# Stacking the attention keys by copies within SBUF instead of a turn through a DRAM scratch

**Trace summary.** One profiled execution on the slowest core, in us unless ns is written; L12 is line 12 of the kernel. 1 busy time (PEld: TensorE's weight loads), 2 busy tenths in 40 slices (PEclk: granted clock), 3 DMA queues, 4 the chain that ended last, 5 costly groups with the idle time before them and its releaser, 6 DMA issues.

```text
span 951.3 us, 35522 instructions
## 1 busy us (share of the span) xinstructions
PE 826.9 (87%) x15910; PEld 563.9 (59%) x15910; DVE 506.4 (53%) x812; ACT 493.2 (52%) x552; POOL 91.9 (10%) x70
## 2 busy tenths in 40 slices
PE   6799999999899989999999899969656669977977
PEld 2457677667577677677677576735212245456466
DVE  3765744544535535535445445247699663354564
ACT  2156677767667667677667677823300122241522
POOL 2000000000000000000000000000256420000000
PEclk9999999999999999999999999989797799997989
DMA  7588587887796895896887797301100000000001
GB/s 201 134 261 192 128 193 174 174 183 169 152 196 150 170 193 140 177 206 148 165 186 174 156 194 166 93 3 42 26 0 0 0 1 1 0 1 1 0 1 45
DMA packets 88400, 109.31 MB, mean 115 GB/s; under 512 B 10048, under 2 KB 83776, under 8 KB 88000
## 3 DMA queue, kind: packets, MB, share of 16 engines
q1 hardware_dynamic: 88256, 107.09, 50.3%
HBM read 78.20 MB, written 27.28 MB: 111 GB/s over the span
## 4 chain that ended last, share of the span: by engine, by line
PE 71%; DVE 19%; issue 6%; DMA 2%; ACT 1%; DVEq 0%; SPq 0%; ACTq 0%
PE PS L452 17%; PE PS L367 11%; PE PS L488 11%; PE PS L357 10%; DVE arena L1223 4%; PE PS L244 4%; DVE arena L1215 3%; DVE arena L377 2%; DVE arena L379 2%; PE PS L684 2%; PE PS L252 2%; DMA arena<-ctx_t 2%; PE PS L231 2%; PE PS L425 2%; PE PS L933 1%
## 5 line engine op out<-in xcount | busy, mean ns | idle before, releaser
L527 ACT ACTIVATE arena<-PS 128x1024 f32<-128x1024 f32 (+1 forms) x416 | 403.0, 1021 | 195.3 <-PE PS L488 195.1
L452 PE MATMUL PS<-arena 128*32 128x128 f32 x6656 | 234.9, 274 | 15.1 <-issue 15.1
L452 PEld LDWEIGHTS PS<-arena 128*32 128x32 f32 x6656 | 191.8, 110 | 62.0 <-issue 52.4
L415 DVE COPY arena<-PS 128x512 f32<-128x512 f32 (+1 forms) x128 | 74.1, 589 | 185.0 <-PE PS L367 185.0
L488 PE MATMUL PS<-arena 64*128 64x128 f16 (+1 forms) x3328 | 137.1, 220 | 10.2 <-issue 7.3
L488 PEld LDWEIGHTS PS<-arena 64*128 64x128 f16 (+1 forms) x3328 | 98.4, 97 | 53.4 <-issue 31.1
L377 DVE TENSOR_SCALAR arena<-PS,WA 128x512 f16<-128x512 f32 (+1 forms) x128 | 81.0, 633 | 92.2 <-PE PS L357 92.0
L367 PE MATMUL PS<-WA,arena 96*32 96x128 f32 (+1 forms) x3264 | 116.5, 277 | 7.7 <-issue 5.3
L357 PE MATMUL PS<-arena,WA 96*32 96x512 f32 (+1 forms) x1024 | 110.3, 523 | 11.2 <-DMA arena<-ctx_t 8.1
L367 PEld LDWEIGHTS PS<-WA,arena 96*32 96x32 f32 (+1 forms) x3264 | 84.3, 109 | 22.9 <-issue 7.2
L432 POOL TENSOR_TENSOR arena<-arena,WA 128x512 f16<-128x512 f32 x32 | 33.3, 1041 | 555.5 <-PE PS L452 528.6
(11 more groups left out here) (181 smaller groups left out, 702.9 us busy)
## 6 DMA issues: line engine op xcount, KB each, us to landing
arena<-k_turn SPq DMA_DIRECT2D x256, 128.0 KB, 4.1
arena<-ctx_t SPq DMA_DIRECT2D x32, 600.4 KB, 6.2
arena<-k_turn SPq DMA_DIRECT2D x128, 144.2 KB, 4.1
k_turn<-arena SPq DMA_DIRECT2D x128, 128.0 KB, 3.0
k_turn<-arena SPq DMA_DIRECT2D x64, 144.2 KB, 2.9
WB<-w_b SPq DMA_DIRECT2D x1, 3402.5 KB, 13.9
arena<-arena SPq DMA_DIRECT2D x12, 128.0 KB, 2.4
X<-x_t SPq DMA_DIRECT2D x1, 1024.0 KB, 8.8
```

The costliest lines, as they stand in the source:

```text
L415: return V.tensor_copy(v_sb[u][0:rows, 4 * g:4 * g + n, :, 0:16], ps[0:rows, bank, 0:n * P].rearrange("p (n h m) -> p n h m", n=n, h=PAIRS))
L452: mm = PE.matmul(ps[32 * c:32 * c + 32, 4 + u, r * P:(r + 1) * P], v_sb[u][0:rows, i, h, :], p_sb[buf][0:rows, h * P:(h + 1) * P], start=( ...
L527: A.activation(p_sb[P_RING[NB * u + i]][0:rows, :].rearrange("p (a n) -> p a n", a=2), ps[0:rows, 2 * par:2 * par + 2, :], ACT.Exp, scale= ...
```

**Starting point.**

- median of 3 runs: 956.04 us (954.43 to 959.81)
- the profiled execution: its own time, its span: 953.09 us, 951.3 us
- TensorE matmul busy: 826.9 us (87% of the span), 15910 instructions
- VectorE, ScalarE busy: 506.4 us (53%), 493.2 us (52%)
- chain that ended last: TensorE 71%, VectorE 19%, issue 6%, DMA 2%
- stretch 316 to 600 us (the hardware loop): TensorE busy 265.58 of 284 us, DMA engines 80% busy, 172 GB/s, granted TensorE clock 0.99
- moved by DMA in the whole span: 109.31 MB; HBM read 78.20 MB, written 27.28 MB

**Reference program.**

```python
q = (query @ Wq + bq).reshape(B, Nq, H, D).transpose(0, 2, 1, 3)
k = (key_value @ Wk + bk).reshape(B, Nkv, H, D).transpose(0, 2, 1, 3)
v = (key_value @ Wv + bv).reshape(B, Nkv, H, D).transpose(0, 2, 1, 3)
attn = jnp.einsum('bhqd,bhkd->bhqk', q, k) * scale
attn = jnp.clip(attn, -CLAMP, CLAMP)
attn = jax.nn.softmax(attn, axis=-1)
...
x = jnp.einsum('bhqk,bhkd->bqhd', attn, v).reshape(B, Nq, Cq)
return x @ Wo + bo
...
x = x + _L0_xattn_ref(_layernorm(x, axis=-1), ctx_768, ...)   # B, Nq, Nkv = 32, 64, 1601
x = x + _L0_attn_ref(_layernorm(x, axis=-1), ...)
x = x + _L0_ffn_ref(_layernorm(x, axis=-1), ...)
```

**Change tried.** The DRAM scratch and its stores are gone. `stack_keys` now copies from `k_parts` to `k_stack` within SBUF: each copy takes one half (high or low) of all 128 partitions and writes it to every fourth partition of the stack, for all four groups. So there are 12 copies in a batch (3 pieces, 2 halves, 2 copies), where there were 6 stores and 12 reads. `k_parts` has a buffer for each batch of the pair. Each row of keys has 1664 columns instead of 1601, and the arena stands first in SBUF, so that runs start at aligned addresses. The host permutes the query weights and masks to the new order of the rows; the matmuls keep their number and shapes.

```diff
-K_COPIES = 4
+K_LOADS = 4
+ROW = 13 * P
+EDGE = 32
 K_PIECES = [(0, 0, CH), (1, CH, 2 * CH), (3, 2 * CH, NKV)]
-K_STORES = 2
...
+        arena = sb("arena", [P, 14 * TOK])
+        k_parts1 = sb("k_parts1", [P, 2 * EDGE + 2 * ROW], F16)[:, 2 * EDGE:]
         WA = sb("WA", [P, WIDTHS[0]])
...
-        arena = sb("arena", [P, 14 * TOK])
...
-        used = [0]
+        used = [EDGE]
...
-        ctx_sb = [carve(NKV)[0:CKV, :] for _ in range(2)]
-
-
-        k_parts = halves(2 * NKV).rearrange("p (a k) -> p a k", a=2)
+        ctx_sb = [carve(ROW)[0:CKV, 0:NKV] for _ in range(2)]
+
+
+        k_parts = [halves(2 * ROW).rearrange("p (a k) -> p a k", a=2),
+                   k_parts1.rearrange("p (a k) -> p a k", a=2)]
         k_stack0 = used[0]
-        k_stack = [halves(4 * NKV).rearrange("p (g k) -> p g k", g=4) for _ in range(2)]
+        k_stack = [halves(4 * ROW).rearrange("p (g k) -> p g k", g=4) for _ in range(2)]
...
-        k_turn = nc.dram_tensor("k_turn", (2, 2, 2, 64, NKV), F16).ap()
...
-        k_stored = [sem("k_stored0"), sem("k_stored1"), sem("k_stored2")]
-        k_stacked = [sem("k_stacked0"), sem("k_stacked1"), sem("k_stacked2")]
+        k_stacked = [[sem("k_stacked%d%d" % (u, piece)) for piece in range(3)] for u in range(2)]
...
             if stacked is not None and c < 3:
-                dve.wait_ge(k_stored[c], stacked)
+                dve.wait_ge(k_stacked[u][c], stacked)
...
-        def store_keys(queue, u, piece):
+        def stack_keys(queue, u, piece):
+
             c, k0, k1 = K_PIECES[piece]
-
-            for half in range(2):
-                queue.dma_start(k_turn[u, half].rearrange("a p k -> p a k")[:, :, k0:k1],
-                                k_parts[64 * half:64 * half + 64, :, k0:k1]).then_inc(k_stored[piece], 16)
-
-        def stack_keys(queue, u, piece):
-            c, k0, k1 = K_PIECES[piece]
-            for half in range(2):
-                rows = k_turn[u, half].rearrange("a (x g) k -> (a x) g k", g=4)[:, :, k0:k1]
-                for c in range(2):
-                    at = 64 * half + 32 * c
-                    queue.dma_start(k_stack[u][at:at + 32, :, k0:k1], rows).then_inc(k_stacked[piece], 16)
+            for a in range(2):
+                for copy in range(2):
+                    queue.dma_start(k_stack[u][2 * copy + a::4, :, k0:k1], k_parts[u][:, a, k0:k1])\
+                        .then_inc(k_stacked[u][piece], 16)
...
             if i in (0, 4, 8):
-                pe.wait_ge(k_stacked[i // 4], 16 * K_COPIES * (b + 1))
+                pe.wait_ge(k_stacked[u][i // 4], 16 * K_LOADS * ((b - u) // 2 + 1))
...
                 for u in range(2):
-                    for piece, (c, k0, k1) in enumerate(K_PIECES):
-                        sp.wait_ge(s["turn_out"], turn(j, 4 + 4 * u + c) + 3)
-                        store_keys(nc.sync, u, piece)
                     if u == 1 and not last:
                         sp.wait_ge(s["turn_ps"], turn(j, 15) + 1)
                         load_context(2 * j + 4, 0)
-                    for piece in range(3):
-                        sp.wait_ge(k_stored[piece], 16 * K_STORES * (2 * j + 3 + u))
+                    for piece, (c, k0, k1) in enumerate(K_PIECES):
+                        sp.wait_ge(s["turn_out"], turn(j, 4 + 4 * u + c) + 3)
                         if piece == 0:
                             sp.wait_ge(s["score_ps"], NB * (2 * j + 1 + u))
                         stack_keys(nc.sync, u, piece)
```

More of the change, by code:

```diff
@@ L180, in perceiver @@
         gq_sb = small[:, 128:128 + NQ]
-        q_back = k_parts[:, 0, 0:4 * P]
+        q_back = k_parts[0][:, 0, 0:4 * P]
         row_neg = small[:, 258:259]
@@ L369, in pe_values, with dve_keys @@
             return mm
-        def dve_keys(dve, c, bank, stacked, high):
+        def dve_keys(dve, u, c, bank, stacked, high):
             k0, n = KCH[c]
-            hi, lo = k_parts[:, 0, k0:k0 + n], k_parts[:, 1, k0:k0 + n]
+            hi, lo = k_parts[u][:, 0, k0:k0 + n], k_parts[u][:, 1, k0:k0 + n]
             if stacked is not None and c < 3:
-                dve.wait_ge(k_stored[c], stacked)
+                dve.wait_ge(k_stacked[u][c], stacked)
             V.tensor_scalar(hi, ps[:, bank, 0:n], bias("x_bk"), None, ALU.add).then_inc(s["k_high"], 1)
@@ L553, in dve_turn @@
                 b = 2 * j + 2 + u
-                dve_keys(dve, c, bank, 16 * K_STORES * b, 4 * b + c + 1)
+                dve_keys(dve, u, c, bank, 16 * K_LOADS * (j + 1), 4 * b + c + 1)
             else:
@@ L756, in _ @@
                 sp.wait_ge(s["turn_out"], c + 1 + 2)
-                store_keys(nc.sync, 0, piece)
-            for piece in range(3):
-                sp.wait_ge(k_stored[piece], 16 * K_STORES)
                 stack_keys(nc.sync, 0, piece)
@@ L764, in _ @@
                 sp.wait_ge(s["turn_out"], AHEAD - 4 + c + 1 + 2)
-                store_keys(nc.sync, 1, piece)
                 if piece == 0:
@@ L768, in _ @@
                     sp.dma_start(ctx_sb[0], ctx_t[2, :, :]).then_inc(ctx_in[0], 16)
-            for piece in range(3):
-                sp.wait_ge(k_stored[piece], 2 * 16 * K_STORES)
                 stack_keys(nc.sync, 1, piece)
@@ L1144, in _ @@
                 dve.wait_ge(s["turn_ps"], i + 1)
-                dve_keys(dve, i, 6 + i % 2, None, i + 1)
+                dve_keys(dve, 0, i, 6 + i % 2, None, i + 1)
             norm_dve(dve, "norm1")
@@ L1155, in _ @@
                 dve.wait_ge(s["turn_ps"], i + 1)
-                dve_keys(dve, i - 12, 6 + i % 2, 16 * K_STORES, i - 7)
+                dve_keys(dve, 1, i - 12, 6 + i % 2, None, i - 7)
             dve.wait_ge(s["first_set"], 3)
@@ L1410 @@
     bih, bhh = f("bih").reshape(3, C), f("bhh").reshape(3, C)
-    stacked = np.stack([(np.arange(2)[:, None, None] * 64 + g * 16 + np.arange(16)[None, None, :]
-                         + np.zeros((2, 4, 16), np.int64)).reshape(P) for g in range(4)])
-    copies = np.arange(P) // 16 % 4
+    stacked = np.stack([(np.arange(2)[:, None, None] * 64 + g * 16 + np.arange(16)[None, :, None]
+                         + np.zeros((2, 16, 4), np.int64)).reshape(P) for g in range(4)])
+    copies, dims = np.arange(P) % 4, np.arange(P) // 4 % 16
     q_back = np.zeros((P, 4, P), np.float32)
@@ L1416 @@
         for row in np.flatnonzero(copies % 2 == 0):
-            q_back[row, g, row // 64 * 64 + row % 16 * 4 + g] = 1
+            q_back[row, g, row // 64 * 64 + dims[row] * 4 + g] = 1
     cols = dict({"x_bq%d" % g: i["L0_xattn_bq"][stacked[g]] for g in range(4)},
@@ L1435 @@
         head_mean=head_mean.reshape(P, -1), head_back=head_back.reshape(P, -1), head_mask=mask[turned],
-        q_back=q_back.reshape(P, -1), row_mask=mask[:16, :2][np.arange(P) % 16], bias_a=columns(BIAS_A),
+        q_back=q_back.reshape(P, -1), row_mask=mask[:16, :2][dims], bias_a=columns(BIAS_A),
         sel_num=sel_num.reshape(P, -1), sel_den=sel_den.reshape(P, -1), ident=np.eye(P, dtype=np.float32),
```

**Forecast.** TensorE was taken to bound the cross-attention; 0.7 us of DMA waits, about 2.6 us from shorter gaps and a microsecond at the start made about 4 us: 952 us, 940 to 961 us 8 times in 10.

**Effect.** Run time went down by 4.6%.

The changed kernel takes 913.31 us (median of 4 executions, 911.2 to 915.78); the kernel before, on the same chip, 957.35 us. The ratio is 0.9542, 95% interval 0.9504 to 0.958: 44 us less. The profiled execution spans 909.4 us. The range that was forecast began at 940 us.

What follows compares the result with a forecast made beforehand.

Steps and rivals of the forecast that it cites:

- Where TensorE's time would come from: Cross-attention: TensorE busy 265.58 of 284 us in the hardware loop; at most 0.7 us from DMA waits, the rest indirect.
- its unexplained stop in each iteration: Hardware loop: TensorE stands still about 2.2 us once an iteration, taken for an instruction fetch sharing DMA engines 80% busy.
- The size of that term: TensorE's gap in each loop iteration: shortened by a tenth, 0.2 us, about 2.6 us over 13 iterations.
- The reasoning behind the size: Hardware loop: a third of the key traffic goes, all to or from HBM, so the 2.2 us gap might shorten by a tenth.
- The small terms: Key copies within SBUF about 2.4 us each, at most 0.7 us from TensorE's DMA waits, a microsecond at the start.
- The microsecond at the start: Start of the kernel: a microsecond gained, counted in the sum of about 4 us.
- The other side: Loop: scattered SBUF copies hold DMA engines longer, delaying stacks, context or fetches: about 969 us; slower by over 0.5%: 0.15.

**Why the prediction was wrong.**

**Where TensorE's time would come from: right in kind.** The prediction held that TensorE bounds the attention, that the transfers of the keys are off its path, and that what is to be had is its unexplained stop in each iteration, taken for an instruction fetch that shares the DMA engines. The traces bear that out. TensorE waited 0.7 us in all for data after 60 us, so at most that could come from shorter transfers. And each of its 13 stops over 1 us stood at the same place of a block of 256 of its instructions, one block for each 16 KB packet of the instruction queue, and ended 1.3 to 1.7 us after such a packet had ended. The DMA engines were full around them (share 1.11 from 239.2 to 241.4 us, the stop that the prediction looked at). The Trainium skill says in "DMA: Bandwidth & Descriptors", section "Queues, rings and completion order", that each DMA engine takes turns between the queues that have work for it; that data can hold up an instruction packet is what the trace shows beside it.

**The size of that term: this is the step that failed.** It was put at a tenth of a 2.2 us stop, 0.2 us in each of 13 iterations, 2.6 us. The stops weren't shortened by a tenth, they went: 13 of them with 23.5 us became 1 with 1.07 us. Two more things hang on them that the sum left out. Short stops of 0.5 to 1 us gave 6.0 us. And the granted clock had fallen to 0.5 (1.2 GHz) for 3.4 us behind four of the stops in the attention, and no longer did: the intervals in those stretches took 13.4 us, and the same ones 7.3 us after. The main cause of the outcome is that TensorE waits less for its instructions: with the same 14888 matmuls the attention ended at 583.8 instead of 623.5 us, and of these 39.7 us, 29.0 us fell away at the places where a new packet of instructions is needed (37.05 us before, 8.02 us after), 6.1 us with the slower clock, and 4.5 us elsewhere.

**The reasoning behind the size.** A third of the key traffic goes, so the stop was scaled by a small part of that. Two things were wrong in it. First, the packets that stay also became shorter: 1 KB took 75.4 ns in the mean before and 48.9 ns after, so the share fell from 0.79 to 0.45 and not by a third. Second, the delay of a fetch doesn't follow the mean share: without the stores the share was 0.62 and TensorE still spent 26.7 us at these places. The delay lies ahead of the packet more than in it. Counted from the place of the last new packet, 256 instructions earlier, the next packet began after 1.39 us in the median before, after 2.1 to 4.0 us at the 13 stops, and after 0.73 us in the changed kernel; the packet itself took 1.27 us in the median before and 1.16 us after.

A reading of this goes by queues. SyncE takes about 0.7 us to issue one copy. A 128 KB copy gives each of the 16 engines 8 packets, 0.39 us of work at 48.9 ns; read from the scratch it was 0.62 us at 77.6 ns (measured with the stores left out). So a read all but fills the time until the next is issued, and the queue that a 600 KB context load leaves behind doesn't drain: the engines stayed over 90% busy for up to 12.9 us on end. The copies leave nearly half the time free and the longest such stretch is 4.3 us. That this length is what a fetch suffers from is argued, not shown, and it isn't the whole of it, as the table below has it.

**What the runs show of the cause, and what they don't.** Load put back on the changed kernel, which moves none of its data and for which no compute engine waits, brought the stops back: 512 runs of 1 KB from DRAM to DRAM behind each piece gave 937.7 us (ratio 0.984 instead of 0.954) with 6 stops over 1 us. So the stops depend on what the DMA engines carry, and not only on where the keys lie or how many buffers they have. The same number of runs within SBUF gave 929.9 us (0.967) with 3 stops, so load that never touches HBM costs something and DRAM traffic seems to cost more. In both, 8 us were waits for a late context load, so they overstate what the stops cost. Taking only the stores away from the kernel before gave a ratio of 0.989: the mean share fell to 0.62, but the bursts of reads stayed 12.9 us long and 9 stops stayed. Spacing out the reads of the second batch of each pair, in the kernel before, halved the stops (7, 10.0 us) but made the context late and the kernel 3.3% slower, so it didn't test the time.

From the traces, the kernels in the order of the time that TensorE spent at the 109 places of a new packet after 60 us of the attention:

```
                                            traced      at the   DMA share   longest stretch
                                            execution   places   240 to 560  over 90% busy
kernel before                               953.1 us    37.1     0.79        12.9 us
the same, stores left out                   943.1       26.7     0.62        12.9
the same, keys aligned                      937.0       25.6     0.73        13.3
the same, reads spaced out                  998.5       18.9     0.64         4.5
changed kernel, idle load DRAM to DRAM      930.0       18.5     0.76        10.3
changed kernel, idle load within SBUF       930.6       15.6     0.72        10.8
changed kernel, keys not aligned            918.2        9.7     0.45         4.6
changed kernel                              911.2        8.0     0.45         4.3
```

Neither the share nor the longest full stretch puts them in this order. The four that read the keys back from DRAM stand above the four that don't, whatever their share, if only just in one case (18.9 and 18.5 us, from one execution each). What in these reads delays a fetch, their longer packets, the queue ahead of the engines or HBM itself, stays open.

**What each part gave.** Copies within SBUF without the alignment: 919.2 us, ratio 0.963. Alignment without them: 937.5 us, 0.981. Both: 0.954. The stores alone are about one point by the time and 10.4 us by the places of a new packet; with the stores left out there was also a new wait of 5.8 us for a context load. By subtraction, the reads' way through DRAM is the largest part.

**The small terms.** A copy within SBUF was put at 2.4 us from issue to landing; it took 2.2 us for the first batch of a pair and 3.3 us for the second. It didn't matter: after 60 us TensorE waited for none of them. The microsecond at the start didn't come: the first score matmul began at 40.8 us before and 40.9 us after.

**The other side.** Copies scattered to every fourth partition in runs of 1 KB were feared to hold the engines longer. They held them shorter, by a third for each packet.

**What to carry to other kernels.**

When the bounding engine stops and the profile names nothing that it waited for, look for what shares the DMA engines with its instruction packets before writing the stop off as fixed: count its instructions up to each stop, and compare the end of the stop with the packets of the instruction queue and with the DMA share in the microseconds around it. A transfer that nobody waits for can still cost the bounding engine time, and neither its bytes nor the mean DMA share sized that cost here. What to ask besides is whether the DMA engines get a pause between issues, and whether the data goes through DRAM. A stop can also have a second price: the clock that falls behind it, here behind four of thirteen.

**What the runs showed of the hardware.**

- Instructions of TensorE come by a DMA queue of their own, beside the data: one packet of 16 KB about every 5 us (127 in the span), 256 instructions of TensorE each. All 47 stops of over 1 us with nothing named, in eight traces, stood at the same place of such a block, and in the kernel before they ended 1.3 to 1.7 us after the packet.
- Data in the DMA engines that nothing waits for delays these packets: idle copies within SBUF raised the time at the places of a new packet from 8.0 to 15.6 us, idle copies from DRAM to DRAM to 18.5 us. The packets then began later (in the median 1.06 and 1.32 us behind the place of the last one, against 0.73 us) and took no longer (1.12 and 1.06 us, against 1.16 us).
- A run of 1 KB within SBUF took 48.9 ns in the mean of a packet, aligned, and 50.7 ns, misaligned; through the DRAM scratch (stores and reads) 64.6 ns aligned and 75.4 ns misaligned.
- Behind four of the thirteen stops the granted clock fell to 0.5 for 3.4 us, beginning at most 1.3 us after the stop's end.
